# Five buffers in place of three for the rows of x in the second phase of an attention and feed-forward kernel

### What is the reference?

```python
x = x + _layernorm(_L0_attn_ref(_layernorm(x), ...))
x = x + _layernorm(_L0_ffn_ref(_layernorm(x), weight, ln_gamma, ln_beta))

def _L0_ffn_ref(x, weight, ln_gamma, ln_beta):
    xn = (x - mu) * rsqrt(var + LN_EPS) * ln_gamma + ln_beta
    beta = mean(abs(weight))
    w_q = clip(round(weight / (beta + EPS)), -1, 1)
    gamma = max(abs(xn))                       # over the whole tensor
    xq = clip(xn * QB / gamma, -QB + EPS, QB - EPS)
    return einsum('bsd,du->bsu', xq, w_q) * (gamma * beta / QB)
```

### What does the change do?

The ring has five slots. Three lie where they lay, and two lie in the tensor `qk`, which holds the queries and keys of phase 1 (4096 numbers in each partition, the size of two slots). The slots become a list, and all uses index it. There are two more pairs of semaphores for loads and stores.

```diff
-RING = 3
+RING = 5
@@ build
-        xt2 = reuse(RING * GT * C).rearrange("p (s j c) -> p s j c", s=RING, j=GT)
+        held = reuse(3 * GT * C).rearrange("p (s j c) -> p s j c", s=3, j=GT)
+        late = qk[:, :, :, :, :].rearrange("p b c h t -> p (b c h t)").rearrange("p (s j c) -> p s j c", s=2, j=GT)
+        xt2 = [held[:, 0], held[:, 1], held[:, 2], late[:, 0], late[:, 1]]
@@ block.sync
-                sp.dma_start(xt2[:, slot], x2_dram[g * GT * P:(g + 1) * GT * P, :].rearrange("(j p) c -> p j c", p=P)
+                sp.dma_start(xt2[slot], x2_dram[g * GT * P:(g + 1) * GT * P, :].rearrange("(j p) c -> p j c", p=P)
                              ).then_inc(x2_loaded[slot], 16)
...
-                             xt2[:, g % RING]).then_inc(out_stored[g % RING], 16)
+                             xt2[g % RING]).then_inc(out_stored[g % RING], 16)
@@ normalised, residual, finished
-                    act.activation(xh[:, j], xt2[:, g % RING, j], ACT.Identity, scale=r_all[:, n:n + 1],
+                    act.activation(xh[:, j], xt2[g % RING][:, j], ACT.Identity, scale=r_all[:, n:n + 1],
...
-                    x = xt2[:, g % RING, j]
+                    x = xt2[g % RING][:, j]
```

More of the change, by code:

```diff
@@ L812, in residual @@
                 for j in (2 * h, 2 * h + 1):
-                    act.activation(xt2[:, g % RING, j], xt2[:, g % RING, j], ACT.Identity, bias=y_add[:, j:j + 1]
+                    act.activation(xt2[g % RING][:, j], xt2[g % RING][:, j], ACT.Identity, bias=y_add[:, j:j + 1]
                                    ).then_inc(res_ready, 1)
```

### What did one profiled run look like?

How to read it: one execution, slowest core, us unless ns; L and a number is a source line. 1 busy time by engine, 2 the same in 40 slices (tenths; PEclk the granted TensorE clock), 3 DMA queues, 4 the chain that set the end, 5 groups by cost and what they waited for, 6 DMA issues and landing times.

```text
span 4936.4 us, 158614 instructions
## 1 busy us (share of the span) xinstructions
PE 4172.5 (85%) x68224; PEld 3481.9 (71%) x68288; DVE 3910.6 (79%) x11146; ACT 2275.4 (46%) x5770; POOL 1100.5 (22%) x1133
## 2 busy tenths in 40 slices
PE   1888888888888888888888888888888988888565
PEld 1777777777777777777777777777777777777333
DVE  4788877887788878877888788887887787778576
ACT  2445444544444444544454445444444445444343
POOL 1222222222222222222222222222222222222100
PEclk9999999999999999999999999999999999999777
DMA  2000000000000000000000000000000000000133
GB/s 103 4 15 15 15 11 13 15 15 11 13 15 15 15 8 15 15 15 9 15 15 15 8 15 15 15 11 13 15 15 12 11 15 15 15 9 21 52 115 111
DMA packets 54810, 106.76 MB, mean 22 GB/s; under 512 B 10720, under 2 KB 10720, under 8 KB 53600
## 3 DMA queue, kind: packets, MB, share of 16 engines
q1 hardware_dynamic: 54112, 96.61, 5.7%
HBM read 63.04 MB, written 33.55 MB: 20 GB/s over the span
## 4 chain that ended last, share of the span: by engine, by line
DVE 42%; PE 42%; ACT 7%; issue 4%; DMA 3%; POOL 2%; SPq 0%; DVEq 0%; ACTq 0%; POOLq 0%
DVE cv L919 17%; PE bank L475 16%; PE bank L630 9%; PE bank L542 6%; DVE S L1051 5%; PE bank L600 3%; PE bank L586 3%; ACT cv L712 3%; PE bank L573 2%; DVE o L1059 2%; DVE uc L1020 2%; DVE qk L848 2%; DVE kdec L978 2%; DVE ys L1034 1%; DMA wq<-x_after_attention 1%
## 5 line engine op out<-in xcount | busy, mean ns | idle before, releaser
L919 DVE SCALAR_TENSOR_TENSOR cv<-raw,cw,cv 128x128 f32<-128x128 f32 x4608 | 1486.8, 394 | 651.8 <-ACT cv L712 651.7
L475 PE MATMUL bank<-xnh,wq 128*128 128x128 f16 x24576 | 1573.3, 222 | 286.5 <-DVE sse L904 114.9
L475 PEld LDWEIGHTS bank<-xnh,wq 128*128 128x128 f16 x24576 | 1413.9, 99 | 393.0 <-DVE sse L904 130.2
L750 ACT ACTIVATE pc<-bank 128x512 f32<-128x512 f32 x320 | 192.8, 602 | 872.3 <-PE bank L542 872.3
L1316 POOL TENSOR_TENSOR lc<-at,cst 128x512 f32<-128x512 f32 x320 | 436.8, 1374 | 302.1 <-DVE at L1002 295.5
L630 PE MATMUL bank<-wo,hT 128*128 128x512 f32 x1024 | 478.4, 622 | 2.3 <-DVE hT L1090 2.3
L712 ACT ACTIVATE cv<-bank,cw_now 128x128 f32<-128x128 f32 x1536 | 437.1, 371 | 91.3 <-DVE qk L848 88.3
L1337 POOL TENSOR_TENSOR orr<-ov,half_neg 128x4 f32<-128x4 f32 x128 | 131.9, 1030 | 1495.2 <-DVE ov L1079 1495.2
L707 ACT ACTIVATE raw<-bank,w_scale 128x512 f32<-128x512 f32 x384 | 264.7, 689 | 317.6 <-PE bank L475 317.6
L542 PEld LDWEIGHTS bank<-tc,lc 64*64 64x64 f32 x10240 | 324.5, 135 | 114.8 <-issue 49.5
L542 PE MATMUL bank<-tc,lc 64*64 64x64 f32 x10240 | 368.3, 221 | 15.8 <-POOL lc L1316 12.0
(11 more groups left out here) (165 smaller groups left out, 6373.3 us busy)
## 6 DMA issues: line engine op xcount, KB each, us to landing
xin<-in_L_attn_x SPq DMA_DIRECT2D x64, 256.0 KB, 2.9
xs<-in_L_attn_x SPq DMA_DIRECT2D x64, 256.0 KB, 2.7
x_after_attention<-xs SPq DMA_DIRECT2D x64, 256.0 KB, 2.0
wq<-x_after_attention SPq DMA_DIRECT2D x16, 1024.0 KB, 5.5
out<-wq SPq DMA_DIRECT2D x16, 1024.0 KB, 4.3
wq<-in_L_attn_W_qkvz SPq DMA_DIRECT2D x4, 2048.0 KB, 26.8
wo<-in_L_attn_W_out SPq DMA_DIRECT2D x1, 2048.0 KB, 8.3
wq<-in_L_ffn_weight SPq DMA_DIRECT2D x1, 1024.0 KB, 5.5
```

What stands on the lines that cost most here:

```text
L475: mm = pe.matmul(bank[BANK[name]][:, i * P:(i + 1) * P], wqh[:, k, h, wi, sel * D:(sel + 1) * D], xnh[:, xi, k, :], start=(k == 0 and wi + ...
L750: empty(f"LT{lev}", act.activation(pc[:, :, :], src, ACT.Copy))
L919: dve.scalar_tensor_tensor(out=c4, in0=src, scalar=cw[:, f + j, tap:tap + 1], in1=c4, op0=ALU.mult, op1=ALU.add).then_inc(s["conv_step"], 1)
```

### How fast was the old version?

| what | before |
|---|---|
| time of the profiled execution, us | 4938.36 |
| its span in the trace, us | 4936.4 |
| mean granted clock of TensorE, share of full speed | 0.971 |
| PE / VectorE / ScalarE / GpSimd busy, share of the span | 85% / 79% / 46% / 22% |
| stretch of 4750 to 4800 us: PE / VectorE / ScalarE busy of 50 us | 31.43 / 36.45 / 24.02 |
| the same stretch: granted clock, DMA share | 0.80, 0.33 |
| load of a group of x (1 MB), median from issue to landing, us | 5.5 |
| store of a group (1 MB), median from issue to landing, us | 4.3 |

### What was predicted before the run?

Phase 2 was taken as bound by the store and load round trip, then by VectorE's work with ScalarE's residual and affine. Thirteen groups at 1.88 us saved 24 us, giving 4916 us, range 4908 to 4926.

### Faster or slower?

Change in run time: -0.66%.

With five slots the kernel takes 4905.65 us (median of four runs, 4904.51 to 4906.88), against 4939.14 us before (median of four, 4935.12 to 4940.06). The ratio is 0.9934, with a 95% interval of 0.9917 to 0.9951: 33.5 us, or 0.7%, less.

What follows compares the result with a forecast made beforehand.

Steps and rivals of the forecast that it cites:

- the round trip leaves the path: Phase 2 ring: five slots put the store and load round trip two groups ahead, off the chain of waits.
- VectorE's work, with the residual and one affine behind it, closes the loop: Phase 2 with five slots: VectorE's own work, then ScalarE's residual and one affine, set the loop, 16.0 us, taken as 16.1.
- the loop of 16.1 us: Phase 2: new time per group of 512 rows, against 17.98 us on average before.
- the 24 us: Phase 2: total gain, 13 groups whose loads waited for a store, 1.88 us each.
- the end: Phase 2 after the last group's split: no term in the sum of 13 x 1.88 = 24 us.
- hold the first group back by about 5 us: Start of phase 2: five loads at once, if they share bandwidth, could delay the first group by about 5 us.
- The way to the other side: Phase 2, group 4739.32 to 4757.39: if 18.07 us is VectorE's true pace, nothing gained, 4945 us; same 0.06, slower 0.02.
- the clock: PE in phase 2: the gain came from the higher granted clock; PE kept busy would save 10 to 30 us.
- a warmer PE: PE in phase 2: a warmer PE could add some microseconds of gain.

### Why was the prediction right in its direction and too small in its size?

**The main cause.** With three buffers the load of a group waits until a store three groups earlier has landed, and that round trip closed 12 of the 13 loops compared: 2.96 us of VectorE's split and last add, 9.84 us of store and load, 5.02 us of ScalarE's normalising, residual and affine, 17.8 us from split to split (read in a run with five buffers and the loads issued as late as with three, whose loop is the old one, 17.97 us on average). More buffers issue the load at least a group earlier and the loop falls to 15.71 us, in which no transfer stands. Shown by two runs: with those late loads the kernel took 4940.74 us against 4939.70 before (ratio 0.9993 to 1.0012); with four buffers it took 4909.44 us, a ratio of 0.9935 to before, where five have 0.9934.

**Right: the round trip leaves the path.** ScalarE's waits for a load went from 32.9 us to none.

**Right for five loops of 13: VectorE's work, with the residual and one affine behind it, closes the loop.** In the clean loops after, in which VectorE's statistics wait for no product, the shift is done 13.24 us after the split, and the next split comes 2.14 us after the shift, 15.38 us in all. In the other eight the chain runs through ScalarE's normalising and PE's transposes and first products, a path that the prediction did not have; they take 15.53 to 16.31 us, 4.2 us more in all than eight clean ones would.

**Mis-sized: the loop of 16.1 us, and with it the 24 us.** The prediction took the new loop from one group of the trace before, whose rows had been there in time: 13.86 us to the shift and 2.10 us behind it, rounded up. Those 13.86 us still held a wait of VectorE for PE, 0.50 us before one statistics instruction:

```profile
4670.86 0.70 DVE L1221 BATCH_NORM_STATS2 y_st<-bank 128x6 f32<-128x512 f32 x1 [0.50 <-PE bank L663]
```

Without such a wait it is 13.24. The rounding from 16.0 to 16.1 alone cost 1.3 us over thirteen loops. The mean over clean and other loops is 15.71, so a loop lost 2.27 us and not 1.88, and thirteen gave 29.5 us and not 24.4. Nearly all of it is VectorE's idle time: its waits for PE's products fell by 18.2 us in phase 2 and its waits for the first affine by 11.5.

**Put at nothing: the end.** The prediction ended its sum at the split of the last group. From there to the end the kernel takes 33.00 us and not 36.12, and VectorE's waits for PE's products fall by 2.9 us there. How much of these 3.1 us is the change's doing is open: the run with five buffers and late loads, whose loops are the old ones, takes 34.37 us for the same stretch.

**The start cost less than feared.** Five first loads at once were said to hold the first group back by about 5 us, a term that the sum left out. From the last tile of phase 1 to the third group's split it is 2.6 us more, 48.0 against 45.4. But the three other kernels whose first loads are three at once take 47.2 to 47.4 us there, so most of the 2.6 us is probably scatter. With two of the five loads issued later, VectorE's wait for GpSimd's reduction was 7.74 us and not 8.77, so about 1 us of it hangs on the loads.

Loops, end and start make 29.5 + 3.1 - 2.6 = 30.0 us in phase 2, where 24 were forecast. The other 3.8 us between the two profiles lie in phase 1, which is the same code: over six profiles its end scatters by 7.2 us. Such scatter probably makes up the distance from 30.0 to the measured 33.5, though only one execution of each kernel was profiled: the kernel with four buffers, whose phase 2 is as short (285.1 us), came out 30.3 us below the kernel before. Even the full 30 us, taken from the 4940.0 us that the prediction started from, would have given 4910 us, inside its range; the lower bound of 4908 left about 2 us below that for such scatter.

**The way to the other side was misread.** It was one group of 18.07 us in which ScalarE waited last for VectorE's shift and not for a load. Such a wait was taken as a possible sign of VectorE's own pace. But the shift was late since VectorE had waited for products that PE had started late, on rows that had come late one turn before:

```profile
4734.31 2.93 ACT L800 ACTIVATE wq<-wq,m_all,r_all 128x512 f32<-128x512 f32 x4 [3.41 <-DMA wq<-x_after_attention]
...
4743.92 0.70 DVE L1221 BATCH_NORM_STATS2 y_st<-bank 128x6 f32<-128x512 f32 x1 [1.66 <-PE bank L663]
...
4745.65 0.70 DVE L1221 BATCH_NORM_STATS2 y_st<-bank 128x6 f32<-128x512 f32 x1 [0.81 <-PE bank L663]
```

After the change ScalarE waits last for the shift in every clean loop, and that loop takes 15.4 us.

**A rival that fell: the clock.** The granted clock of the middle of phase 2 rose from 0.78 to 0.83 with five buffers, so the gain could have been PE's; the prediction itself allowed a warmer PE some microseconds. But PE's work did not become faster: the products of the first 15 groups took 113.3 us of PE before and 113.5 with five buffers, the transposes of all 16 took 57.6 and 57.4. The mean clock rose as the same work filled a shorter time: the higher clock came with the shorter loop and did not make it. With three buffers and idle PE time filled with matmuls the mean rose further, to 0.86, and the kernel took 4941.77 us, no faster than before (ratio 0.9998 to 1.0017); that run alone does not settle it, since the products in it took 115.6 us. The Trainium skill, page "TensorE: Matmul & The Clock Gate", part 1, says that the throttled state is the default and that activity releases it; the trace agrees, 0.78, 0.83 and 0.86 in the order of the three kernels' PE busy times (120.62, 140.00 and 147.57 of 200 us).

### What carries over to other kernels?

A ring of buffers is deep enough when the round trip from the last use of a slot to its next filled state (here 9.8 us of store and load) fits into the time that the added slots give (one loop of 15.7 us for each); here one slot more gave all of the gain, and the second gave none. When such a round trip closes a loop, add up the loop from the chain of waits, and then look for the next loop with every wait taken out, also those that are late effects of the first: the waits for engines downstream shrink too. A group of the old trace that happens to be undisturbed is a good sample of the new loop, but its own remaining waits have to be taken off; what is left is then the shortest loop (15.38 us here), and the mean (15.71 us) lies above it where another engine is nearly as slow. The mean granted clock of a stretch does not tell how fast the work in the loop ran: compare the busy time of the same instructions.

### What did the runs show of the hardware?

The time that SyncE takes to issue a load was not constant: 0.36 us in the steady loop, but with five loads of 1 MB issued behind each other the last two took 3.67 us together, and with four the last took 1.41 us. The same two loads, issued about 10 us later, took 0.91 us. In the changed kernel:

```profile
4622.85 1.47 SPq L421 DMA_DIRECT2D wq<-x_after_attention  x3
4624.36 3.67 SPq L421 DMA_DIRECT2D qk<-x_after_attention  x2
...
4672.65 0.36 SPq L421 DMA_DIRECT2D wq<-x_after_attention  x1
```

In this kernel SyncE has nothing else to do at that point, so it costs nothing. The store of 1 MB landed faster than the load: 4.3 us against 5.5 to 5.7 in the medians.
